# The last stage of an attention kernel: four load buffers, sums inverted in place, the last output kept on the chip

**Trace summary.** How to read it: one execution, slowest core, us unless ns; L and a number is a source line. 1 busy time by engine, 2 the same in 40 slices (tenths; PEclk the granted TensorE clock), 3 DMA queues, 4 the chain that set the end, 5 groups by cost and what they waited for, 6 DMA issues and landing times.

```text
span 2818.2 us, 54512 instructions
## 1 busy us (share of the span) xinstructions
PE 2577.2 (91%) x19401; PEld 1143.0 (41%) x19424; DVE 1656.0 (59%) x1340; ACT 1552.7 (55%) x2830; POOL 1054.0 (37%) x654
## 2 busy tenths in 40 slices
PE   3899999999996999999999999999999999796785
PEld 1344444444442444444444444444344344342232
DVE  6633443544454676776776766766767667562433
ACT  3422222222224776776776777777677777674341
POOL 1000000000004555654654655556555556453442
PEclk9999999999997999999999999999999999997898
DMA  7211011011006122122122121221221221203443
GB/s 270 94 63 38 25 63 62 12 51 63 31 33 139 36 64 71 38 65 59 44 72 52 45 76 38 59 75 33 64 64 47 65 52 50 54 19 107 150 137 120
DMA packets 168624, 190.34 MB, mean 68 GB/s; under 512 B 94948, under 2 KB 113892, under 8 KB 168372
## 3 DMA queue, kind: packets, MB, share of 16 engines
q1 hardware_dynamic: 163988, 175.02, 21.4%
q10 hardware_dynamic: 4384, 11.82, 1.3%
HBM read 110.91 MB, written 75.76 MB: 66 GB/s over the span
## 4 chain that ended last, share of the span: by engine, by line
PE 54%; issue 6%; ACT 4%; DMA 2%; POOL 2%; DVE 2%; SPq 0%; ACTq 0%; POOLq 0%
PE scores_out L1086 18%; PE scores_out L1115 16%; PE scores_out L1127 9%; PE search L907 5%; ACT probs L1286 3%; PE search L925 2%; PE search L1181 1%; PE scores_out L1091 1%; PE search L930 1%; POOL probs_low L1040 1%; DMA parts<-inverse_scratch 1%; POOL parts L1065 1%; DVE row_max L940 1%; PE scores_out L1109 1%; PE search L914 1%
## 5 line engine op out<-in xcount | busy, mean ns | idle before, releaser
L1286 ACT ACTIVATE probs<-scores_out 128x512 f32<-128x512 f32 (+3 forms) x2304 | 1230.3, 560 | 548.4 <-PE scores_out L1086 332.0
L1040 POOL TENSOR_TENSOR probs_low<-probs 128x1024 f16<-128x1024 f32 (+1 forms) x576 | 957.1, 1663 | 764.8 <-ACT probs L1286 757.6
L940 DVE TENSOR_REDUCE row_max<-search 128x4 f32<-128x2048 f32 x420 | 963.0, 2293 | 340.2 <-PE search L907 340.2
L1086 PE MATMUL scores_out<-q_sb,k_sb 97*64 97x512 f16 (+3 forms) x4608 | 820.9, 373 | 94.7 <-ACT probs L1286 45.2
L1115 PE MATMUL scores_out<-probs,v_sb 128*64 128x512 f32 (+1 forms) x2304 | 614.7, 589 | 0.0
L1086 PEld LDWEIGHTS scores_out<-q_sb,k_sb 97*64 97x64 f16 x4608 | 271.8, 108 | 720.5 <-ACT probs L1286 543.2
L323 PE MATMUL gate_up_ps<-xt_part,gate_up 128*128 128x512 f16 x1536 | 341.4, 381 | 5.2 <-ACT gate L421 3.8
L1127 PE MATMUL scores_out<-probs,v_parts 128*64 128x512 bf16 (+2 forms) x2304 | 344.0, 358 | 0.0
L1021 POOL MEMSET k_sb<- 1x4096 f16 x1 | 3.5, 3506 | 757.2 <-POOLq L58 757.2
L1127 PE MATMUL scores_out<-probs_low,v_parts 128*64 128x512 f16 (+2 forms) x1152 | 230.4, 349 | 9.5 <-POOL probs_low L1040 9.5
L323 PEld LDWEIGHTS gate_up_ps<-xt_part,gate_up 128*128 128x128 bf16 x1536 | 147.7, 98 | 186.6 <-issue 8.7
(11 more groups left out here) (136 smaller groups left out, 1789.8 us busy)
## 6 DMA issues: line engine op xcount, KB each, us to landing
out_scratch<-out_sb SPq DMA_DIRECT2D x120, 256.0 KB
qk_scratch<-qk_part SPq DMA_DIRECT2D x128, 128.0 KB, 2.1
v_scratch<-v_rows SPq DMA_DIRECT2D x32, 512.0 KB, 2.6
v_sb<-v_scratch SPq DMA_DIRECT2D x16, 1024.0 KB, 11.6
parts<-out_scratch SPq DMA_DIRECT2D x32, 512.0 KB
attn_part<-qk_scratch SPq DMA_DIRECT2D x30, 512.0 KB
k_sb<-qk_scratch SPq DMA_DIRECT2D x96, 128.0 KB, 2.5
q_sb<-qk_scratch SPq DMA_DIRECT2D x48, 224.0 KB, 3.7
```

The lines of the kernel that those rows point to most:

```text
L940: ins = nc.vector.reduce_max(row_max[:, g * TB:(g + 1) * TB, j], banks[:, :, :], AX.X)
L1040: nc.gpsimd.tensor_tensor(probs_low[:, buf, 0:width], probs[:, n % NP_BUF, 0:width], probs_high[:, n % NP_BUF, 0:width, 1], ALU.subtract)\
L1086: mm = nc.tensor.matmul(bank[h:h + 2 * D, 0:width], k_sb[s][0:ROWS + 1, j * P + h:j * P + h + 2 * D], q_sb[s][0:ROWS + 1, i * QT + q0:(i + ...
L1286: nc.scalar.activation(probs[:, n % NP_BUF, col:col + width], scores[m % BANKS][:, 0:width], ACT.Exp, scale=EXP_SCALE).then_inc(exp_done, 1)
```

**Old kernel.**

| what | value |
| --- | --- |
| time, median of 3 | 2828.34 us (2827.95 to 2830.82) |
| the profiled execution's own time | 2820.01 us |
| its span in the profile | 2818.2 us |
| PE busy | 2577.2 us, 91% |
| DVE busy | 1656.0 us, 59% |
| ACT busy | 1552.7 us, 55% |
| POOL busy | 1054.0 us, 37% |

**Task.**

```python
xn = _layernorm(x)                                   # x: (1, 4096, 512)
scores = einsum('bhqd,bhkd->bhqk', Qf, Kf) / sqrt(32)    # causal
out = einsum('bhqk,bhkd->bhqd', softmax(scores), V)      # 16 heads
attn = einsum('bto,co->btc', out.transpose(0, 2, 1, 3).reshape(B, T, C), W_proj)
x = x + attn + ffn(xn)
```

**Modification.** The maximum of the projection weights is found during the token stage, one chunk of 128 rows per tile, and the factors made of it are kept. The ring of load buffers has four places: the two of before and the q and k buffers of the even heads, free by then. Units 0 to 2 are loaded during the next-to-last head. The first 12 heads' sums are inverted ahead; the sums of the last four heads (chunk 3) come in as full planes with the unit and are added and inverted in place by VectorE. The last tile's projection stands behind the slots: its first three chunks go first, the fourth follows in four pieces of 128 columns. The last head's last output does not go to memory; its four planes of 32 rows are copied from `out_sb` into the buffer on the chip.

```diff
@@ token stage, VectorE (SyncE loads w_chunk in tiles 0 to 3, GpSimd reduces over partitions)
+                if 1 <= t <= CC:
+                    dve.wait_ge(chunk_in, 16 * t)
+                    nc.vector.tensor_reduce(w_peak[:, t - 1:t], w_chunk, AX.X, ALU.max,
+                                            apply_absolute_value=True).then_inc(chunk_peak, 1)
+                if t == CC:
+                    dve.wait_ge(chunk_peak, CC)
+                    nc.vector.reduce_max(w_peak[:, CC:CC + 1], w_peak[:, 0:CC], AX.X).then_inc(proj_peak, 1)
+                if t == CC + 1:
+                    dve.wait_ge(proj_peak_all, 1)
...
@@ attention stage
-RING = 2
+RING = 4
-EARLY = H - 2
+EARLY = H - P // D
-FIRST_DUE = 16
+FIRST_DUE = 13
 def unit_slot(u):
     i, c = divmod(u, CC)
+    if i == NT - 1:
+        return tile_due(i - 1) + c + 1
     return tile_due(i - 1) + (c + 1) * (tile_due(i) - tile_due(i - 1)) // CC
-TAIL = tile_due(NT - 1) + 3 + TB + 1
+TAIL = NPAIR + PV_LAG + OUT_LAG
-        parts = sb("parts", [P, RING, 4, QT], F32)
+        parts = sb("parts", [P, 2, 4, QT], F32)
+        ring = [parts[:, b, :, :] for b in (0, 1)] \
+            + [t[0][:, :].bitcast(F32).rearrange("p (k q) -> p k q", k=4) for t in (q_sb, k_sb)]
+        def last_planes(eng, planes):
+            eng.wait_ge(out_copied, (LAST_IT + 1) * (2 * NT) + 2)
+            eng.wait_ge(attn_ready, NUNIT - RING)
+            for k in planes:
+                at = k // 2 + k % 2 * 2
+                eng.dma_start(ring[(NUNIT - 1) % RING][P - D:P, at, :],
+                              out_sb[k * D:(k + 1) * D, 1, :]).then_inc(last_in, 16)
@@ GpSimd, next-to-last head
-                if n == PEAK_SLOT + 1:
-                    pool.wait_ge(peak_ready, 1)
-                    nc.gpsimd.partition_all_reduce(w_peak[:, 1:2], w_peak[:, 0:1], P,
-                                                   bass.bass_isa.ReduceOp.max).then_inc(peak_all, 1)
@@ TensorE, behind the slots
+            pe.wait_ge(attn_low, NUNIT - 1)
+            for b in range(TB):
+                m = NB - TB + b
+                pe.wait_ge(y_ready, m - TILES + 1)
+                project(m, range(CC - 1))
+            for b in range(TB):
+                pe.wait_ge(last_low, b + 1)
+                project(NB - TB + b, (CC - 1,)).then_inc(proj_ready, 1)
@@ VectorE
+            def invert_sums(u):
+                part, done = ring[u % RING], u // CC + 2
+                dve.wait_ge(parts_in[u % RING], 32 * (u // RING + 1))
+                nc.vector.tensor_tensor(part[:, 2, :], part[:, 2, :], part[:, 3, :], ALU.add).then_inc(sums_added, 1)
+                dve.wait_ge(sums_added, done)
+                nc.vector.reciprocal(part[:, 2, :], part[:, 2, :]).then_inc(sums_inverted, 1)
+                dve.wait_ge(sums_inverted, done)
+
             def normalise(u):
-                part = parts[:, u % RING, :, :]
+                part = ring[u % RING]
+                if u == 0:
+                    dve.wait_ge(pv_done, LAST_IT * NIT + NPAIR + NP_BUF)
+                if u % CC == CC - 1:
+                    invert_sums(u)
                 dve.wait_ge(parts_added, u + 1)
...
@@ SyncE; units 0 to 2 are issued during the next-to-last head
+            def load_unit(u):
+                i, c = divmod(u, CC)
+                part, done = ring[u % RING], parts_in[u % RING]
+                if u >= RING:
+                    sp.wait_ge(attn_ready, u - RING + 1)
+                if c == CC - 1:
+                    for b in (0, 1):
+                        sp.wait_ge(out_saved[b], ((HALF * 2 - 1) * (NT // 2) + 1) * 16)
+                    if i < NT - 1:
+                        sp.wait_ge(out_saved[i % 2], ((HALF * 2 - 1) * (NT // 2) + i // 2 + 2) * 16)
...
+                sp.dma_start(part[0:rows, 0:2, :], planes[:, 0, :, :].rearrange("x r q -> r x q")).then_inc(done, 16)
+                if c == CC - 1:
+                    sp.dma_start(part[0:rows, 2:4, :], planes[:, 1, :, :].rearrange("x r q -> r x q"))\
+                        .then_inc(done, 16)
+                else:
...
             for i in range(NT):
                 for c in range(CC):
-                    u = i * CC + c
-                    if c == CC - 1:
-
-                        sp.wait_ge(out_saved[i % 2], ((HALF * 2 - 1) * (NT // 2) + i // 2 + 2) * 16)
...
-                        sp.wait_ge(sums_inverted, i + 2)
-                        sp.dma_start(spread(scratch["inverse"][EARLY:H, i * QT:(i + 1) * QT]), late[:, 0, :])\
-                            .then_inc(inverse_saved, 16)
-                        sp.wait_ge(inverse_saved, 16 * (i + 2))
...
-                if i >= 2:
-                    store_y(i - 2)
+                    if i * CC + c >= 3:
+                        load_unit(i * CC + c)
+                if i >= 3:
+                    store_y(i - 3)
+            store_y(NT - 3)
+            last_planes(sp, (1, 3))
             store_y(NT - 2)
```

More of the change, by code:

```diff
@@ L82, in token_phase @@
         row_max = keep["row_max"]
+        w_chunk = stage[:, :, :].rearrange("p k i -> p (k i)")[:, 2 * I - C:2 * I]
+        w_peak, w_factor = keep["w_peak"], keep["w_factor"]
         raw = fuse_part[:, :, :, :].rearrange("p k i t -> p (k i t)").bitcast(F32)\
@@ L125, in token_phase @@
         swapped = sem("swapped")
-        w_factor = sem("w_factor")
+        qkv_factor = sem("qkv_factor")
         factors_ready = sem("factors_ready")
@@ L150, in token_phase @@
         search_used = sem("first_search_used")
+        chunk_in = sem("proj_chunk_in")
+        chunk_peak = sem("proj_chunk_peak")
+        proj_peak = sem("proj_peak")
+        proj_peak_all = sem("proj_peak_all")
         searches = [first_batches(t) for t in range(NT)]
@@ L217, in _ @@
                                  scratch["qk"][0, 0, 0:D, r * P:(r + 1) * P]).then_inc(rep_in[t % 2], 16)
+                if t < CC:
+                    if t > 0:
+                        sp.wait_ge(chunk_peak, t)
+                    sp.dma_start(w_chunk, a["w_proj"][t * P:(t + 1) * P, :]).then_inc(chunk_in, 16)
             for k in (0, 1):
@@ L251, in _ @@
                                                    bass.bass_isa.ReduceOp.max).then_inc(peak_all, 1)
+            pool.wait_ge(proj_peak, 1)
+            nc.gpsimd.partition_all_reduce(w_peak[:, CC + 1:CC + 2], w_peak[:, CC:CC + 1], P,
+                                           bass.bass_isa.ReduceOp.max).then_inc(proj_peak_all, 1)
         @block.tensor
@@ L447, in _ @@
             nc.scalar.activation(feat[:, 5:7, :], feat[:, 2:4, :], ACT.Sqrt).then_inc(feat_root, 1)
-            act.wait_ge(w_factor, 1)
+            act.wait_ge(qkv_factor, 1)
             act.wait_ge(swapped, 2)
@@ L545, in tile @@
                         normalise(t + 1, b)
+                if 1 <= t <= CC:
[7 more added lines that the diff above has]
+                    dve.wait_ge(proj_peak_all, 1)
+                    then_step(nc.vector.tensor_scalar(w_factor[:, 1:2], w_peak[:, CC + 1:CC + 2], 1e-30, 1.0 / W_TOP,
+                                                      ALU.max, ALU.mult))
+                    nc.vector.reciprocal(w_factor[:, 0:1], w_factor[:, 1:2])
+                    nc.vector.tensor_tensor(w_factor[:, 2:3], w_factor[:, 1:2], keep["v_scale"][:, :], ALU.mult)
                 if first:
@@ L646, in _ @@
             nc.vector.tensor_scalar(keep["v_scale"][:, :], factor[:, 6:7], C * W_TOP / FUSE_TOP, None,
-                                    ALU.mult).then_inc(w_factor, 1)
+                                    ALU.mult).then_inc(qkv_factor, 1)
             dve.wait_ge(root_ready, 1)
@@ L741 @@
 LATE_SLOT = 12
-PEAK_SLOT, FACTOR_SLOT, W_HIGH_SLOT, W_SPLIT_SLOT = 3, 9, 11, 13
+W_HIGH_SLOT, W_SPLIT_SLOT = 11, 13
 HALVES = (0, 2 * D)
 LOADS = 6 * 16
-RING = 2
+RING = 4
 HALF = H // 2
@@ L791, in tile_due @@
     return max(tile_end(i) + DUE, FIRST_DUE + i * PER_TILE) if i >= 0 else 0
-def inverse_slot(i):
-    return max(tile_end(i) + DUE - 5, tile_due(i - 1) + 4)
 def unit_slot(u):
     i, c = divmod(u, CC)
+    if i == NT - 1:
+        return tile_due(i - 1) + c + 1
     return tile_due(i - 1) + (c + 1) * (tile_due(i) - tile_due(i - 1)) // CC
 NUNIT = NT * CC
-units_in = lambda slot: [u for u in range(NUNIT) if unit_slot(u) == slot]
-pieces_in = lambda slot: [(i, slot - tile_due(i) - 3) for i in range(NT) if 0 <= slot - tile_due(i) - 3 < TB]
-TAIL = tile_due(NT - 1) + 3 + TB + 1
+units_in = lambda slot: [u for u in range(NUNIT - 1) if unit_slot(u) == slot]
+pieces_in = lambda slot: [(i, slot - tile_due(i) - 3) for i in range(NT - 1) if 0 <= slot - tile_due(i) - 3 < TB]
+TAIL = NPAIR + PV_LAG + OUT_LAG
 def attention_phase(nc, a, keep, scratch, out):
@@ L828, in attention_phase @@
         w_proj = sb("w_proj_sb", [P, 2, CC, C], F16)
-        late_sums = sb("late_sums", [P, 2, 2, QT // LATE_SPREAD], F32)
-        w_peak = sb("w_peak", [P, 2], F32)
-        w_factor = sb("w_factor", [P, 3], F32)
-        parts = sb("parts", [P, RING, 4, QT], F32)
```

(134 more changed lines are left out.)

16 lines of the change are left out of this document (removed).

**After the run.** Run time went down by 2.8%.

The changed kernel took 2750.95 us (median of 4, 2749.97 to 2754.48) against 2829.58 us for the kernel before (2827.95 to 2831.12): a ratio of 0.9724, 95% interval 0.971 to 0.9737, or 79 us less. The profiled execution took 2750.61 us, with a span of 2748.5 us. PE busy is now 2568.9 us (93%).

A forecast was written before the change was run, and what follows sets the result against it. TensorE was taken to bound the kernel until about 2418 of 2818 us, then to wait for others. Savings of 11 us (next-to-last head), 46 us (last head) and 20 us (end) sum to 77 us: 2752 us, range 2730 to 2784.

The forecast's parts named there:

- the three places: Start of the next-to-last head, about 11 us; the last head, 46 us; the end, about 20 us; together 77 us less.
- The next-to-last head, 11 us: At its start, moving the projection weights' maximum from GpSimd there into the token stage frees about 11 us of TensorE waiting.
- The last head, 46 us: Four buffers, early loads and no sums' trip through memory nearly remove TensorE's waits: about 192 us, not 238.
- The path from a late load to TensorE: Last head: TensorE stood still because GpSimd, which also makes the low halves it needs, waited 110 us for loads.
- The inversions on VectorE, 20 us of holding: Last head: eight sums and inversions right ahead of projections hold TensorE some 3 us per tile, 20 us in all.
- The end, 20 us: After the last head: output kept on the chip and three quarters of 48 matmuls done meanwhile save about 20 us.
- The rival: VectorE with inversions and fuller transfers holds every tile by 15 us, eating all gains: 2840 us; chance of slower 0.02.

**Why the prediction was right.**

The time forecast was 2752 us, the measured one 2751 us, and the three places it named are the three that gave. The main cause is the last head: it became 39 us shorter in the traces (238.8 to 199.7 us), since the loaded units of the projection no longer come late. GpSimd's wait for them there fell from 100 to 16 us and TensorE's idle time from 55 to 26 us.

Point by point:

- The next-to-last head, 11 us by moving the maximum of the projection weights into the token stage. Right: with that part alone the kernel took 2816.3 us against 2827.5 us, 11 us less, and the token stage did not become longer.
- The last head, 46 us by four buffers, early loads and no trip of the sums through memory. Right in direction, 39 us in the traces. The prediction took the three as one. They are not a sum: undone singly in the changed kernel, two buffers, with one early load fewer, made the last head 16 us longer (17.5 us in the time), late first loads 16 us (16.7 us in the time), and in a kernel that had the other two but kept the sums' trip it was 22 us longer than as changed, more together than the 39 us. Added to the kernel before, four buffers gave 9 us and the early loads another 7 us. The trip is the largest, as far as it can be told from the smaller shifts of the schedule that came with its removal: with it SyncE's queue stood 54 us in the trip's waits, and TensorE waited 19.5 to 22.1 us per last head for the fourth chunks of tiles in all four kernels that kept it, but 0.2 to 7.6 us in the five without it.
- The path from a late load to TensorE. The prediction had TensorE stand still because GpSimd, which also makes the low halves of the probabilities that TensorE needs, waits for loads. The trace of the kernel before shows another path: none of TensorE's waits in the last head ended with GpSimd. TensorE waited 29.6 us for ScalarE's exponentials, 19.5 us for the fourth chunk of a tile and 5.3 us for an output buffer. At the head's start a late unit went through GpSimd, VectorE and ScalarE, and ScalarE's fixed order put the unit's copy ahead of the exponentials that TensorE needed:

```profile
2557.05 1.26 POOL L1065 TENSOR_TENSOR parts<-parts 128x512 f32<-128x512 f32 x1 [12.89 <-DMA parts<-inverse_scratch]
...
2558.34 1.30 DVE L1213 TENSOR_TENSOR v_parts<-parts 128x512 f32<-128x512 f32 x1 [26.55 <-POOL parts L1065]
...
2559.67 0.63 ACT L1351 ACTIVATE attn_part<-v_parts 128x512 f16<-128x512 f32 x1 [11.78 <-DVE v_parts L1213]
...
2560.21 1.07 ACT L1286 ACTIVATE probs<-scores_out 128x512 f32<-128x512 f32 x2
...
2560.84 0.64 PE L1086 MATMUL scores_out<-q_sb,k_sb 97*64 97x512 f16 x2 [12.09 <-ACT probs L1286]
```

- The inversions on VectorE, 20 us of holding. The size was wrong: with a cheap operation in place of the seven in the last head the kernel took 7 us less (10 us less in that head; the eighth, in four pieces, stands behind it). VectorE does take 3.35 us for each, but most of that falls into time in which TensorE has work. What the prediction left out made up for it: in the changed kernel TensorE still waited 22 us for exponentials (16 times), and 14.5 us were there without inversions too.
- The clock was left out. In the last head the granted clock rose from 0.86 to 0.95, and TensorE's busy time for about the same matmuls fell from 183.8 to 173.4 us; in the kernel before the low readings lie where TensorE had waited. Two windows of its trace (start:end, length; busy us and instructions of PE, PEld, DVE, ACT, POOL; granted clock, DMA share, GB/s):

```profile
2587.00:2592.00 5.00, 0.00 (x0) 0.00 (x0) 2.52 (x2) 0.12 (x1) 3.11 (x2) 0.50 0.20 74
2592.60:2597.80 5.20, 5.20 (x14) 1.66 (x16) 2.75 (x2) 0.88 (x2) 2.20 (x2) 0.52 0.49 135
```

In 5.0 us without work the granted clock was 0.50, the lower of its two levels (1.2 of 2.4 GHz); the 12 matmuls of a projection behind that wait took 5.2 us at 0.52, where 12 such matmuls at 2729.9 us took 2.7 us at 1.00. So about a fourth of the 39 us are faster matmuls behind shorter waits, and the idle time that was saved is 30 us.

- The end, 20 us. Right: 37.3 to 16.4 us. Its reason was only partly the output kept on the chip: with the last output sent through memory the end was 25.0 us, so 8.6 us are that and 12 us the rest: three quarters of the projection done meanwhile, which the prediction named too, and the sums' trip, which it did not name there. How the 12 us divide is open.

The rival, that inversions and fuller transfers hold every tile by 15 us, did not come: the DMA rate in the last head rose from 134 to 167 GB/s, and GpSimd still waited only 16 us for units. The forecast hit the timed 79 us partly by luck: the traced parts add up to 70 us, the traced execution of the kernel before was faster than every timed one, and inversions priced too high stood in for waits that the sum left out.

**What to carry to other kernels.**

Where one queue issues all loads in order, a dependent trip (load, compute, store, load back) in that queue delays every load behind it; take the trip out together with adding buffers or early loads. Here the early loads gave 7 us with the trip kept and 17 us without it. Work that looks costly on an engine (3.35 us for an inversion) can be cheap where the other engines seldom wait for it: here it cost 1 to 1.5 us each. A wait of TensorE cost twice here, as idle time and at the lower granted clock after it (5.2 instead of 2.7 us for 12 matmuls). To find what a late load costs, follow the waits to TensorE: a copy that stood first in ScalarE's order held the exponentials behind it. A library operation of a fraction of a microsecond (0.38 us here, 11 us for the kernel) on an engine that others wait for belongs where that engine is idle.

**What the runs showed of the hardware.**

The reduction over partitions itself took 0.38 us in the kernel before, but GpSimd stood 7.1 us between it and the next ordinary instruction, and waited for nothing that the profile shows. The chain of waits before, at the start of the next-to-last head:

```profile
2425.90 1.77 issue
2427.67 0.38 POOL w_peak L1058
2428.04 0.07 POOLq L1040 x2
2428.11 7.09 issue
2435.21 0.83 POOL probs_low L1040
```

The Trainium skill's page "GPSIMD Engine Reference", section "Instruction dispatch", says that the first call to a freshly loaded kernel pays an invisible load of about 6 us. The trace shows a gap of the same order, 7.1 us, on the way back to the ordinary operation; whether it is such a load no run here shows.

VectorE's multiplication with the inverse sums, two inputs in on-chip memory, took 0.69 us beside an idle GpSimd and up to 2.37 us beside a busy one (2704.92 us in the changed kernel, inside a GpSimd pair that ran from 2704.85 for 4.19 us); GpSimd's sums of two planes took 1.27 or about 1.72 us. The Trainium skill's page "SBUF — State Buffer", section "Who interferes with whom", says that a VectorE instruction with two such inputs contends with a GpSimd instruction that reads there, and the spread of these durations agrees.
